# A two-layer transformer kernel: x transposed by the host, constants in two transfers, a product on GpSimd, loads in another order, eight residual buffers

## The diff under test

- The host gives x a second time, transposed (`xT`); the kernel loads it as float16, in four blocks of 512 tokens, straight into the buffer that held the transposed x, and the sixteen transposes of x are gone. The order of the first loads changes.
- The constants come in two transfers in place of 17; the row of ones is set by VectorE.
- The last product of a weight tile (times the block's scale) moves from VectorE to GpSimd, ahead of the tile's store on GpSimd's own program. Scales alternate between two places; from tile 11 on the result goes to one of two other buffers.
- Tile 18's load is issued ahead of W1's (tile 17's is as before).
- The second input tile of the quantized feed-forward is quantized after the MLP's last sums, not before them.
- The output projection has eight residual buffers in place of four.

```diff
@@ buffers and helpers
+        CB = sb("consts_b_s", [128, 256], F16)
+        CF = sb("consts_f_s", list(dram["consts_f"].shape), F32)
...
-        X2 = [ROT[:, 0:1024], ROT[:, 1024:2048], BCT[0][:, :], BCT[1][:, :]]
+        X2 = [ROT[:, 0:1024], ROT[:, 1024:2048], BCT[0][:, :], BCT[1][:, :], KVN[:, :]]
+        X2 += [QSC[:, i * 1024:i * 1024 + 1024] for i in range(3)]
...
+        def scales_at(k):
+            return 192 if k % 2 else 64
+        def result_of(k):
+            return QSC[:, 2048:3072] if k < 11 else BCT[k % 2]
@@ TensorE
-                    e.wait_ge(x_tr[tt].at("x"))
+                    e.wait_ge(xT_ld[tt // 4].at("all"))
...
-                e.wait_ge(x2_ld[tt % 4].at("oproj", tt))
+                e.wait_ge(x2_ld[tt % 8].at("oproj", tt))
@@ VectorE, weight_tiles
                     if k:
+                        e.wait_ge(pl.at("result", k - 1))
+                    if 0 < k < 12:
                         e.wait_ge(qw_st[(k - 1) % 2].at(k - 1))
                     h.tensor_tensor(q, x, mag, op=ALU.subtract).then_inc(*dv.inc("wx", k))
-                    after()
-                    h.tensor_tensor(grp(q), grp(q), spread(64), op=ALU.mult).then_inc(*dv.inc("wq", k))
@@ VectorE, MLP
                 if tc == QC - 1:
                     quant_input(0)
-                    quant_input(1)
...
+            quant_input(1)
@@ GpSimd
             def weight_tile_out(k):
                 src, t, dst, dt, c, w = WQT[k]
-                e.wait_ge(dv.at("wq", k))
-                h.dma_start(out=dst[dt * 128:(dt + 1) * 128, c:c + w], in_=QSC[:, 2048:2048 + w]
+                e.wait_ge(dv.at("wx", k))
+                if k == 11:
+                    e.wait_ge(dv.at("v", TT - 1))
+                if k >= 13:
+                    e.wait_ge(qw_st[k % 2].at(k - 2))
+                h.tensor_tensor(result_of(k)[:, 0:w].rearrange("p (g c) -> p g c", c=16),
+                                QSC[:, 2048:2048 + w].rearrange("p (g c) -> p g c", c=16),
+                                QG[:, scales_at(k):scales_at(k) + w // 16].unsqueeze(2).broadcast_to([128, w // 16, 16]),
+                                op=ALU.mult).then_inc(*pl.inc("result", k))
+                e.wait_ge(pl.at("result", k))
+                h.dma_start(out=dst[dt * 128:(dt + 1) * 128, c:c + w], in_=result_of(k)[:, 0:w]
                             ).then_inc(*qw_st[k % 2].inc(k))
...
-            def l0_x(i):
-                h.dma_start(out=blk(GV, i, 1024), in_=dram["x"][i * 128:(i + 1) * 128, :]).then_inc(*x0_ld[i].inc("x"))
+            def l0_x(c):
+                for ft in range(FT):
+                    h.dma_start(out=blk(G2, ft, T, c * CW, c * CW + CW), in_=dram["xT"][ft * 128:(ft + 1) * 128, c * CW:c * CW + CW]
+                                ).then_inc(*xT_ld[c].inc("all"))
...
+            l0_row("bq", 0)
             l0_x(0)
             l0_weight("Wq", WAB)
-            l0_row("bq", 0)
-            for i in range(1, TT):
-                l0_x(i)
-            l0_row("bk", 1)
             weight_tile_in(0)
+            l0_x(1)
             weight_tile_in(1)
-            e.wait_ge(x_tr[TT - 1].at("x"))
+            l0_x(2)
+            l0_x(3)
+            l0_row("bk", 1)
             l0_weight("Wk", G3[:, 0:8192])
...
                 if k == 16:
+                    weight_tile_in(18)
                     e.wait_ge(mm.at("fk", TT - 1))
                     l0_weight("W1", G4, 4, MLP, "W1a")
                     e.wait_ge(mm.at("kv", "all"))
                     l0_weight("W1", GV, 4, MLP, "W1b", 4)
...
-                elif k != 7 and k + 2 < 68:
+                elif k not in (7, 16) and k + 2 < 68:
                     weight_tile_in(k + 2)
@@ SyncE
-            for n in cs:
-                h.dma_start(out=cs[n][:, :], in_=dram[n][:, :]).then_inc(*const_ld.inc())
-            for v in cols:
-                h.dma_start(out=cols[v][:, :], in_=dram[v + "_col"][:, :]).then_inc(*const_ld.inc("all"))
+            h.dma_start(out=CB[:, :], in_=dram["consts_b"][:, :]).then_inc(*const_ld.inc())
+            h.dma_start(out=CF[:, :], in_=dram["consts_f"][:, :]).then_inc(*const_ld.inc("all"))
...
-            for tt in range(TT):
-                e.wait_ge(x0_ld[tt].at("x"))
-                turned(G2, tt, blk(GV, tt, 1024), x_tr[tt], "x")
...
             def x2_tile(tt):
-                if tt >= 4:
-                    e.wait_ge(mm.at("oproj", tt - 4))
+                if tt >= 8:
+                    e.wait_ge(mm.at("oproj", tt - 8))
...
-            for tt in range(4):
+            for tt in range(8):
                 x2_tile(tt)
             for tt in range(TT):
                 e.wait_ge(ac.at("oproj", "ln", tt))
                 turned(G2, tt, blk(G1, tt, D), x3_tr[tt // 4], "x3")
-                if tt + 4 < TT:
-                    x2_tile(tt + 4)
+                if tt + 8 < TT:
+                    x2_tile(tt + 8)
```

More of the change, by code:

```diff
@@ L26 @@
 BF = np.float16
+COLUMNS = (("bfq", FT), ("b1", MLP // 128), ("gq", FT), ("betaq", FT), ("gk", FT), ("betak", FT), ("abq", NH), ("abk", NH),
+           ("mu_r", FT), ("mu_k", FT), ("ga", FT), ("ba", FT))
 class Sig:
@@ L73, in build_core_program @@
     din("x", (T, D))
+    din("xT", (D, T))
     dram["y"] = nc.dram_tensor("y", [T, D], F32, kind="ExternalOutput").ap()
[L75 to L79, removed]
+    din("consts_b", (128, 256), F16)
+    din("consts_f", (128, 256 + sum(n for _, n in COLUMNS)))
     for w in ("Wq", "Wk", "Wv", "Wfq", "Wfk", "awq", "awk", "awv", "out_W", "W_r", "W_k", "W_v"):
@@ L83, in build_core_program @@
     din("W2", (MLP, D))
-    for v, n in (("bfq", FT), ("b1", MLP // 128), ("gq", FT), ("betaq", FT), ("gk", FT), ("betak", FT),
-                 ("abq", NH), ("abk", NH), ("mu_r", FT), ("mu_k", FT), ("ga", FT), ("ba", FT)):
-        din(v + "_col", (128, n))
     for v in ("gv", "betav"):
@@ L118, in build_core_program @@
         XST = sb("XST", [128, D], F32)
[L119 to L123, removed]
+        CB = sb("consts_b_s", [128, 256], F16)
+        CF = sb("consts_f_s", list(dram["consts_f"].shape), F32)
+        cs = {"identb": CB[:, 0:128], "trimask": CB[:, 128:256], "identf": CF[:, 0:128], "headmask": CF[:, 128:256]}
+        cols, c0 = {}, 256
+        for v, n in COLUMNS:
+            cols[v] = CF[:, c0:c0 + n]
+            c0 += n
+        ones = sb("ones", [1, 128], F16)
         STAT = sb("STAT", [128, 64], F32)
         QSC = sb("QSC", [128, 3072], F16)
-        QG = sb("QG", [128, 192], F32)
+        QG = sb("QG", [128, 256], F32)
         BR = sb("BR", [1, 2112], F16)
-        DUM = sb("DUM", [128, 512], F16)
+        DUM = sb("DUM", [1, 400], F16)
         KVN = sb("KVN", [128, 8 * 128], F16)
@@ L157, in build_core_program @@
         x2_tr = [sig(f"x2_block_transposed{i}", 16) for i in range(QC)]
-        x0_ld = [sig(f"x_staged{i}", 16) for i in range(TT)]
-        x_tr = [sig(f"x_transposed{i}", 16) for i in range(TT)]
+        xT_ld = [sig(f"x_block_loaded{i}", 16) for i in range(QC)]
         q_tr = [sig(f"q_block_transposed{i}", 16) for i in range(QC)]
@@ L172, in build_core_program @@
         x2_st = sig("x2_stored", 16)
-        x2_ld = [sig(f"x2_tile_loaded{i}", 16) for i in range(4)]
+        x2_ld = [sig(f"x2_tile_loaded{i}", 16) for i in range(8)]
         y_st = [sig(f"y_stored{i}", 16) for i in range(4)]
@@ L211, in build_core_program @@
         QKW = BIG[:, 49152:65536]
-        X2 = [ROT[:, 0:1024], ROT[:, 1024:2048], BCT[0][:, :], BCT[1][:, :]]
+        X2 = [ROT[:, 0:1024], ROT[:, 1024:2048], BCT[0][:, :], BCT[1][:, :], KVN[:, :]]
+        X2 += [QSC[:, i * 1024:i * 1024 + 1024] for i in range(3)]
         YST = [WAB[:, i * 2048:i * 2048 + 2048].bitcast(F32) for i in range(4)]
         ident = cs["identb"]
-        ones = cs["ones_b"]
         ORDER = ("ffn", "qkv", "attn", "oproj")
@@ L267, in pe_program @@
             e.wait_ge(const_ld.at("all"))
+            e.wait_ge(dv.at("ones"))
             def chain(banks, lhs, rhs, extra=None):
@@ L506, in pe_program @@
                       [[blk(WAB, ft, 1024, 0, 512), blk(WAB, ft, 1024, 512, 1024)] for ft in range(FT)]
-                      + [[X2[tt % 4][:, 0:512], X2[tt % 4][:, 512:1024]]],
+                      + [[X2[tt % 8][:, 0:512], X2[tt % 8][:, 512:1024]]],
                       (ones[0:1, 0:128], [BR[0:1, 1056:1568], BR[0:1, 1568:2080]])).then_inc(*mm.inc("oproj", tt))
@@ L693, in weight_tiles @@
                     w = WQT[k][5]
-                    ng = w // 16
+                    ng, s0 = w // 16, scales_at(k)
                     x = WST[staging(k)][:, 0:w]
@@ L708, in weight_tiles @@
                     after()
-                    h.tensor_scalar(QG[:, 64:64 + ng], QG[:, 0:ng], 6e-12, 1.0 / 6.0, op0=ALU.max, op1=ALU.mult
+                    h.tensor_scalar(QG[:, s0:s0 + ng], QG[:, 0:ng], 6e-12, 1.0 / 6.0, op0=ALU.max, op1=ALU.mult
                                     ).then_inc(*dv.inc())
                     after()
```

(48 more changed lines are left out.)

## The computation

```python
x = _layernorm(x + _L0_attn_ref(x, ...))  # Q, K, V = LN(x W + b); phi = tanh(. Wf + b) + 1; linear attention with
                                          # K weighted by a softmax score; a = LN(out); a + gelu(a W1) W2, + x
x = _layernorm(x + _L0_ffn_ref(x, w_gate, w_up, w_down))
x = _layernorm(x + _L1_attn_ref(x, ...))  # causal softmax attention over 16 heads
x = _layernorm(x + _L1_ffn_ref(x, ...))   # token shift; sigmoid(xr W_r) * (relu(xk W_k)^2 W_v)

def _L0_ffn_ref(x, w_gate, w_up, w_down): # H = 1024, I = 2816
    def fp4_quant_dequant(x):             # blocks of 16 along the last dimension
        scale = jnp.maximum(jnp.max(jnp.abs(xb), -1, keepdims=True) / 6.0, 1e-12)
        idx = jnp.searchsorted(_MID, jnp.abs(xb / scale))
        return _GRID[idx] * jnp.sign(xb) * scale
    def fp4_linear(x, w):
        return jnp.einsum('bsk,nk->bsn', fp4_quant_dequant(x), fp4_quant_dequant(w))
    return fp4_linear(silu(fp4_linear(x, w_gate)) * fp4_linear(x, w_up), w_down)
```

## Baseline

| what | value |
| --- | --- |
| time, median of 3 runs | 2481.73 us (2478.09 to 2487.2) |
| profiled execution: its own time, its span (slowest core) | 2491.76 us, 2490.1 us |
| spans of the eight cores | 2461.3 to 2490.1 us |
| busy: PE, DVE, ACT, POOL | 2058.2 (83%), 1686.3 (68%), 710.5 (29%), 250.9 us (10%) |
| chain that ended last: PE, DVE, issue, ACT, SPq, DMA | 36%, 35%, 8%, 7%, 5%, 5% |
| moved in the first 62 us slice of the span | 168 GB/s |
| one weight tile on DVE (L706 at 415.32 to the end of L727 at 424.49) | 9.2 us |

### Profiler output for the unedited kernel

One profiled execution on the slowest core, in us unless ns is written; L12 is line 12 of the kernel. 1 busy time (PEld: TensorE's weight loads), 2 busy tenths in 40 slices (PEclk: granted clock), 3 DMA queues, 4 the chain that ended last, 5 costly groups with the idle time before them and its releaser, 6 DMA issues.

```text
span 2490.1 us, 28482 instructions; the slowest of 8 cores (2461.3 to 2490.1 us)
## 1 busy us (share of the span) xinstructions
PE 2058.2 (83%) x9468; PEld 852.7 (34%) x9468; DVE 1686.3 (68%) x2513; ACT 710.5 (29%) x971; POOL 250.9 (10%) x445
## 2 busy tenths in 40 slices
PE   2888797399597998769999999969988888779777
PEld 0333233144243443323444444424322222224333
DVE  0778876466888888758778888834445656535665
ACT  0352322163030303001122221200038888623122
POOL 2211012002111110100000000010012222310000
PEclk9898898699798999888889999989999999889889
DMA  9986358528426262996121221190020000082001
GB/s 168 167 130 110 60 104 164 115 50 186 161 79 209 69 213 66 205 194 103 31 41 41 41 41 41 37 180 27 1 34 1 1 1 1 10 151 60 34 34 68
DMA packets 296400, 213.43 MB, mean 86 GB/s; under 512 B 242882, under 2 KB 243138, under 8 KB 294722
## 3 DMA queue, kind: packets, MB, share of 16 engines
q1 hardware_dynamic: 260546, 108.83, 20.3%
q0 software_dynamic: 35712, 102.79, 20.0%
HBM read 174.36 MB, written 38.27 MB: 85 GB/s over the span
## 4 chain that ended last, share of the span: by engine, by line
PE 36%; DVE 35%; issue 8%; ACT 7%; SPq 5%; DMA 5%; another core or an unknown queue 2%; DVEq 1%; POOL 1%; ACTq 0%; POOLq 0%
PE ps L274 30%; ACT BIG L646 5%; DVE BST L738 4%; SPq L1240 3%; DVE QG L706 3%; DVE QSC L725 2%; PE ps L485 2%; DMA BIG<-BIG 2%; DVE QSC L727 2%; DVE QSC L716 1%; DVE BIG L1047 1%; DVE QSC L719 1%; DVE XST L714 1%; DVE XST L721 1%
## 5 line engine op out<-in xcount | busy, mean ns | idle before, releaser
L274 PE MATMUL ps<-BIG 128*128 128x512 f16 x5568 | 1286.5, 392 | 251.9 <-DMA BIG<-BIG 68.0
L274 PEld LDWEIGHTS ps<-BIG 128*128 128x128 f16 x5568 | 551.9, 101 | 965.0 <-issue 426.0
L646 ACT ACTIVATE BIG<-ps 128x1024 f16<-128x1024 f32 (+1 forms) x320 | 262.0, 934 | 58.3 <-PE ps L469 58.0
L395 PE MATMUL ps<-BIG 128*128 128x512 f16 x1024 | 235.9, 392 | 40.2 <-DMA BIG<-w2scr 35.5
L485 PE MATMUL ps<-BIG 128*128 128x512 f16 (+3 forms) x640 | 183.3, 370 | 35.5 <-POOL BIG L1194 17.7
L613 ACT ACTIVATE BIG<-ps,b_s 128x512 f16<-128x512 f32 x128 | 87.5, 686 | 357.2 <-PE ps L274 356.9
L274 PE MATMUL ps<-BIG,KVN 128*128 128x512 f16 (+1 forms) x768 | 169.5, 384 | 19.3 <-DVE bct L976 12.1
L395 PEld LDWEIGHTS ps<-BIG 128*128 128x128 f16 x1024 | 101.4, 100 | 173.0 <-issue 64.5
L738 DVE BATCH_NORM_STATS2 BST<-ps 128x6 f32<-128x512 f32 x128 | 82.9, 690 | 96.0 <-PE ps L278 91.7
L469 PE MATMUL ps<-BIG 64*128 64x512 f16 (+3 forms) x640 | 119.4, 365 | 14.1 <-ACT BIG L646 11.7
L274 PEld LDWEIGHTS ps<-BIG,KVN 128*128 128x128 f16 x768 | 77.6, 102 | 111.8 <-issue 61.6
(11 more groups left out here) (173 smaller groups left out, 2000.9 us busy)
## 6 DMA issues: line engine op xcount, KB each, us to landing
BIG<-w2scr SPq DMA_DIRECT2D x128, 256.0 KB, 4.7
wgoA<-QSC POOLq DMA_DIRECT2D x44, 256.0 KB, 2.9
BIG<-x POOLq DMA_DIRECT2D x32, 256.0 KB, 14.5
w2scr<-W POOLq DMA_DIRECT2D x32, 256.0 KB, 8.1
BIG<-W POOLq DMA_DIRECT2D x8, 1024.0 KB, 32.1
y<-BIG SPq DMA_DIRECT2D x16, 512.0 KB, 2.9
XST<-w_gate POOLq DMA_DIRECT2D x12, 512.0 KB, 11.5
XST<-w_up POOLq DMA_DIRECT2D x11, 512.0 KB, 5.6
```

The lines of the kernel that those rows point to most:

```text
L274: last = h.matmul(bank, lhs[j], rhs[j][b], start=(j == 0), stop=(j == n - 1 and extra is None))
L395: last = h.matmul(DB[j][half], blk(G3, k2, 512, j * 128, j * 128 + 128), blk(WAB, k2 % 8, 1024, half * 512, half * 512 + 512), start=(k2 = ...
L646: h.activation(prob(n)[:, :, q0:512], PSW[n % 2][:, :].rearrange("p (h c) -> p h c", c=512)[:, :, q0:512], AF.Exp).then_inc(*ac.inc("attn" ...
```

## Timing with the edit

Run time went down by 3.4%.

The changed kernel takes 2402.15 us (median of 5 runs, 2394.11 at best) against 2487.2 us of the kernel before on the same chip; the ratio is 0.9655, 95% interval 0.9615 to 0.9695, so 76 to 96 us are gone. Medians hold a few runs in which one die ran at a lower clock; the ratios leave those out.

A forecast was written before the change was run, and what follows sets the result against it. Before the feed-forward stage, VectorE and late transfers were taken to set the end, with TensorE waiting. Gains of 35 + 36 + 25 + 12 = 108 us from 2481.7 gave 2374 us, range 2335 to 2420.

The forecast's parts named there:

- start: Start and first transposes: of TensorE's 68.0 us waiting for BIG<-BIG transposes, 35 us of a possible 42 would go.
- weight tile 18: Tile 18's load queued behind W1: VectorE idles 43.07 us, TensorE waits 39.0; loading ahead of W1 gains 36 us.
- MLP: TensorE waits 63.0 us for VectorE's late sums; moving the product to GpSimd gives 8.7 us a tile, gaining 25 us.
- output projection: Output projection: 18.2 us of waits for x2scr; tile 8 still queues behind transposes, so 12 us gained.
- The other 24 us, waits behind the sixteen x transposes: At the start: these waits should mostly go too, but VectorE is nearly full there; part of the 35 us.
- The slower end: MLP loop: GpSimd and VectorE hinder each other, 12.4 us a tile or longer, about 2555 us; chance of slower 0.04.

## Review

### Why the prediction was right in direction and range, and which of its terms were not

The prediction was 2374 us, 108 us less, as 35 (start) + 36 (weight tile 18) + 25 (MLP) + 12 (output projection). The kernel took 2402 us, inside the range of 2335 to 2420; the events of the traces give 25 + 26 + 29 + 12 = 92 us on the median core. Some of this agreement is luck, as two terms were off in mechanism and others made up for it.

Four runs took parts of the change away or added them. In them plain copies stood for the transposing DMAs; the kernels before and after with plain copies have the same ratio as the real ones, 0.966, and gain 79 us on the median core.

**The main cause** is that VectorE no longer stands still beside W1's load; of the parts of the gain it is the largest that a run took away. Before the change weight tile 18's load was queued behind W1: VectorE idled 43.07 us and TensorE waited 39.0 us for the division. Now TensorE's wait is gone, and the stretch from the complete key sums to the first GELU is 26 us shorter (25 with plain copies). It took two parts of the change together, the order of the load and a second result buffer. With only the load moved ahead of W1 in the kernel before, VectorE waited 36.8 us for the store of tile 17, which was behind W1 too, and the stretch was 5 us shorter. With the load put back behind W1 in the changed kernel, VectorE waited 51.3 us for it, and the kernel took 25 us longer on the median core, 30 by the ratios. With the product, and so the single result buffer, back on VectorE, it took 40 and 49 us longer, 20 of them in this stretch; with the product on VectorE but two result buffers these 20 us were gone.

**Weight tile 18, counted 36, measured 26.** The step "With the load ahead of W1 I count 36 us" failed twice. The load's order was not sufficient: the prediction did not ask what tile 18 waits for next, which is the buffer of its result. The trace of the kernel before had the answer: there tile 17's store, issued at 425.2 us, landed after 42.9 us. And the 39 us did not come in full: TensorE then waited 16.3 us for ScalarE's query features, and ScalarE 16.31 us for the transposes that stand between the division and the first matmul of the MLP.

**The start, counted 35, measured 17.** The first matmul was forecast at 26 us and came at 27.1 on the slowest core, where it had come at 43.7. The step "The other 24 us, waits behind the sixteen x transposes" was a misreading of a total: the row of 68.0 us in three waits was taken for one place. One wait, of 22.5 us, ends at 1649 us, where the second layer's projections wait for the transposes of their input, and it is still 21.4 us. The stretch to the complete key sums is 24.9 us shorter, but about 8 of that is the lighter weight tiles, as the run with the product put back on VectorE showed; the prediction counted those in the MLP alone.

The transposes of x were also not all of the start. TensorE and VectorE wait for the constants before anything else, and VectorE's first wait, before and after, was:

```profile
DVE EPSC L750 <- DMA ba_s<-ba_col: 32.8, 1, 32.8
```

```profile
DVE EPSC L760 <- DMA consts_f_s<-consts_f: 4.8, 1, 4.8
```

With the constants landing at 32.8 us no matmul could have begun at 27.1. How much each of the two changes is worth alone was not tried.

Part of the lead may have been lost again to late transposes. The chain of waits after the change has these two pieces (start, duration); the second ends when VectorE, after 19.7 us of waiting, scales K:

```profile
79.22 23.78 DMA BIG<-BIG
...
140.76 35.30 DMA BIG<-BIG
```

Between 137 and 157 us Wfk's load and the first casts of W2 were issued. That they delay the transpose was not tried; with plain copies the wait was 1.5 us.

**The MLP, counted 25, measured 29.** The mechanism was right: VectorE sets the sums, and the next load, now issued behind GpSimd's product, takes part of the 1.33 us a tile (the product and the gap beside it) back. The product took 1.92 us, not the 2.7 estimated from 256 columns. The last nine tiles of the second block took 9.0 us each, from 665.2 to 746.0 us, against the 8.7 forecast and 9.35 before. These two lines of the changed kernel's timeline show tiles that wait for their loads:

```profile
708.72 1.22 DVE L716 TENSOR_REDUCE QG<-ROT 128x64 f32<-128x1024 f32 x1 [0.47 <-DMA ROT<-w_up]
...
719.38 1.22 DVE L716 TENSOR_REDUCE QG<-XST 128x64 f32<-128x1024 f32 x1 [2.62 <-DMA XST<-w_up]
```

That the sum came out near 25 is in part luck. With plain copies this stretch shrank by 22 us, and putting the product back on VectorE took 13 of them away. Most of the rest lies in the fourth block (8.5 us shorter with plain copies, 6.3 of them still there with the product back), and the prediction had no term for it. The likeliest source is the change that quantizes the second input tile after the sums. Before, VectorE waited 24.18 us for the transposed first tile, and came to the fourth block's sums (L956) without having to wait for TensorE; now it is VectorE that waits there, 23.84 us, for TensorE. This is argued from the traces and not tried alone. Before and after:

```profile
1106.00 1.22 DVE L920 TENSOR_REDUCE QG<-BIG 128x64 f32<-128x1024 f16 x1 [24.18 <-DMA KVN<-ROT]
...
1111.82 4.87 DVE L956 SCALAR_TENSOR_TENSOR BIG<-BIG,ps 128x512 f16<-128x512 f16 x8
```

```profile
1042.71 4.87 DVE L966 SCALAR_TENSOR_TENSOR BIG<-BIG,ps 128x512 f16<-128x512 f16 x8 [23.84 <-PE ps L418]
```

**The output projection, counted 12, measured 12.** From its first matmul to the first ReLU it took 87.2 us, against 99.6. The 18.2 us of TensorE's waits for x2scr are gone; VectorE now waits 9.4 us for the transposes instead. No run took the eight buffers away alone.

**The slower end** did not come: the loop was put at 12.4 us a tile or more if the product took 10 us; it took 1.92, 3.0 at worst. GpSimd and VectorE do hinder each other, but of the weight tiles' VectorE operations only the short one on the scales was seen held (below).

### What to carry to other kernels

When a transfer is moved ahead of a large load on a queue, follow the chain one step on: whatever its consumer needs next from the same queue, here the store that frees the result buffer, still stands behind that load: moving the load alone gained 5 us here, moving it with a second buffer 25. Before a row of waits is put into a sum, look up where in the span each of its few waits lies: here 22.5 of 68.0 us lay 1600 us behind the start. A shorter wait is worth only what the next event in line leaves of it: 39 us of waiting were 26 us of time.

### What the runs showed of the hardware that was not expected

A 256 KB store issued some 10 us behind W1's 16 MB (as float32 in DRAM) on GpSimd's queue, in the run with the product back on VectorE, landed after 43.1 us, where stores of this size took 2.7 us in the median of the changed kernel. On all eight cores of that run it landed 0.7 to 0.8 us after the last of W1's eight transfers. The Trainium skill (DMA: Bandwidth & Descriptors, Two DMAs through the same engine are not ordered) says that within one queue of one DMA engine descriptors start in order; the trace fits this.

A short VectorE operation that begins inside GpSimd's product ends only just after it. On 64 columns L719 takes 0.195 us in the median; here it began 1.21 us into a product that ran from 690.59 to 692.51 us, took 0.76 us and ended at 692.56. On the eight cores L719 began inside a product 220 times, and every time ended 0.04 to 0.19 us after it. VectorE and GpSimd in the changed kernel:

```profile
690.48 1.22 DVE L716 TENSOR_REDUCE QG<-ROT 128x64 f32<-128x1024 f32 x1
691.80 0.76 DVE L719 TENSOR_SCALAR QG<-QG 128x64 f32<-128x64 f32 x1
```

```profile
690.59 1.92 POOL L1126 TENSOR_TENSOR bct<-QSC,QG 128x1024 f16<-128x1024 f16 x1 [5.22 <-DVE QSC L737]
```

The reduction beside it (L716) kept its 1.22 us; no instance of it was longer. The Trainium skill (SBUF — State Buffer, SBUF: two separate sides) says that the two engines share one port pair as an exclusive lock, which a VectorE operation takes only in some modes or with two inputs in SBUF. Both lines fit this; in which mode L719 runs, no row shows.

Moving a tile in 256-byte pieces with plain DMAs in place of transposing ones changed the whole kernel by less than 1% (0.9926); SyncE's issue of one fell from 1.23 us at the least to 0.59, and the first matmul began at 44.4 us either way.
